# Row normalisation of the feed-forward part on ScalarE, with a reordered schedule for the layer stack

### What is the reference?

```python
for i in range(DEPTH):                      # DEPTH = 6
    x = attn_layer(shift_tokens(x), Wqkv[i], q_scale[i], k_scale[i], Wo[i]) + x   # 16 heads of 64, window 64
    x = ffn_layer(shift_tokens(x), ln_g[i], ln_b[i], W1[i], b1[i], W2[i], b2[i]) + x

def shift_tokens(t):                        # second half of the features comes from the row before
    a, s = jnp.split(t, 2, -1)
    s = jnp.pad(s, ((0, 0), (1, 0), (0, 0)))[:, :-1]
    return jnp.concatenate([a, s], -1)

def ffn_layer(x, g, bln, W1, b1, W2, b2):
    mu = x.mean(-1, keepdims=True)
    var = ((x - mu) ** 2).mean(-1, keepdims=True)
    xn = (x - mu) / jnp.sqrt(var + 1e-05) * g + bln
    hg = xn @ W1 + b1
    a, gate = jnp.split(hg, 2, -1)
    return a * jax.nn.gelu(gate, approximate=False) @ W2 + b2
```

### What was edited?

The four instructions that normalise the rows of a sample for the feed-forward part, (x - mean) * rstd, leave VectorE. ScalarE does them as Identity(x * scale + bias) with scale = rstd and bias = shift = -mean * rstd; GpSimd makes shift with two more small instructions. All four slot tables are new. In TensorE's table the order of the dense products is nearly the old one seen as a cycle (the first product for the values moves three places ahead, and the table starts at another point of the cycle); the pieces of attention (scores, turning, weighing) are put between other products than before. The waits of the pieces that are not shown are unchanged.

```diff
@@ -51,67 +51,70 @@
 BANK_USES = ("wo", "w2", "up", "qk", "v", "tr", "xt", "xnt", "gate")
 PAIR_WORK = ("mask", "invert", "low outputs", "exponentials", "move turned", "high outputs")
 PE_SLOTS = [
+    [("wo", 0, 2), ("qk", 2, 1)],
     [],
-    [("turn probs", 0, 5)],
-    [("gate", 2, 3)],
-    [("tr", 1, 1), ("scores", 0, 5), ("wo", 1, 2), ("qk", 4, 1), ("up", 0, 3), ("tr", 2, 1), ("weigh values", 0, 7),
-     ("scores", 0, 4), ("turn probs", 0, 6), ("tr", 3, 1), ("qk", 5, 1), ("up", 1, 3), ("tr", 4, 1),
-     ("scores", 0, 3), ("weigh values", 0, 6), ("qk", 6, 1), ("turn probs", 0, 5), ("up", 2, 3)],
-    [("qk", 7, 1), ("weigh values", 0, 6), ("scores", 0, 3), ("v", 0, 1), ("turn probs", 0, 5), ("w2", 0, 3),
-     ("scores", 0, 2), ("weigh values", 0, 5), ("turn probs", 0, 4), ("wo", 2, 2), ("w2_last", 0, 3), ("wo", 3, 2),
-     ("v", 1, 1), ("tr", 5, 1), ("v", 2, 1), ("v", 3, 1), ("xt", 0, 0), ("tr", 6, 1), ("weigh values", 0, 4),
-     ("scores", 0, 1), ("turn probs", 0, 3), ("tr", 7, 1), ("qk", 0, 0), ("turn probs", 0, 2),
-     ("weigh values", 0, 3), ("xnt", 0, 2), ("qk", 1, 0)],
-    [("scores", 0, 1), ("weigh values", 0, 3), ("wo", 0, 1), ("qk", 2, 0), ("turn probs", 0, 2), ("tr", 0, 0),
-     ("scores", 0, 0)],
-    [("weigh values", 0, 3), ("qk", 3, 0), ("gate", 0, 2)],
-    [("gate", 1, 2)],
+    [],
+    [("scores", 0, 6), ("weigh values", 0, 9), ("turn probs", 0, 8), ("tr", 0, 1), ("qk", 3, 1), ("gate", 0, 3),
+     ("scores", 0, 5), ("weigh values", 0, 8), ("gate", 1, 3), ("gate", 2, 3), ("turn probs", 0, 7), ("tr", 1, 1),
+     ("wo", 1, 2), ("qk", 4, 1), ("up", 0, 3), ("weigh values", 0, 7), ("scores", 0, 4), ("tr", 2, 1), ("tr", 3, 1),
+     ("turn probs", 0, 6), ("qk", 5, 1), ("up", 1, 3), ("tr", 4, 1), ("weigh values", 0, 6), ("scores", 0, 3),
+     ("turn probs", 0, 5), ("v", 0, 1), ("qk", 6, 1), ("up", 2, 3), ("turn probs", 0, 4), ("weigh values", 0, 5),
+     ("scores", 0, 2), ("qk", 7, 1)],
+    [("w2", 0, 3), ("wo", 2, 2), ("turn probs", 0, 4), ("weigh values", 0, 5), ("scores", 0, 2), ("w2_last", 0, 3),
+     ("wo", 3, 2), ("v", 1, 1), ("tr", 5, 1), ("v", 2, 1), ("v", 3, 1), ("xt", 0, 0), ("tr", 6, 1),
+     ("weigh values", 0, 4), ("scores", 0, 1), ("turn probs", 0, 3), ("tr", 7, 1), ("qk", 0, 0), ("xnt", 0, 2),
+     ("weigh values", 0, 3), ("qk", 1, 0), ("turn probs", 0, 2), ("scores", 0, 0)],
+    [],
+    [],
+    [],
 ]
 DVE_SLOTS = [
+    [("xt", 0, 1)],
+    [("mask", 0, 6), ("low outputs", 0, 9), ("xnt", 0, 3), ("scale queries", 1, 2), ("low outputs", 0, 8),
+     ("qk", 0, 1), ("invert", 0, 6), ("mask", 0, 5), ("qk", 1, 1), ("wo", 0, 2), ("low rows", 0, 3), ("qk", 2, 1),
+     ("invert", 0, 5), ("mask", 0, 4), ("low outputs", 0, 7), ("qk", 3, 1), ("gate", 0, 3), ("low outputs", 0, 6),
+     ("gate", 1, 3), ("gate", 2, 3), ("mask", 0, 3), ("wo", 1, 2), ("norm keys", 0, 1), ("invert", 0, 4),
+     ("qk", 4, 1), ("up", 0, 3), ("invert", 0, 3), ("mask", 0, 2), ("low outputs", 0, 5), ("low hidden", 0, 3),
+     ("qk", 5, 1), ("scale queries", 0, 1), ("invert", 0, 2), ("up", 1, 3), ("low outputs", 0, 4),
+     ("low hidden", 1, 3), ("mask", 0, 1), ("up", 2, 3), ("qk", 6, 1), ("mask", 0, 0), ("low outputs", 0, 3),
+     ("invert", 0, 1), ("qk", 7, 1)],
+    [("wo", 2, 2)],
+    [("low hidden", 2, 3)],
     [],
-    [("invert", 0, 7), ("xt", 0, 1), ("low outputs", 0, 9), ("mask", 0, 6), ("norm rows", 0, 3), ("qk", 0, 1),
-     ("invert", 0, 6), ("low outputs", 0, 8), ("xnt", 0, 3), ("mask", 0, 5), ("qk", 1, 1), ("wo", 0, 2),
-     ("low outputs", 0, 7), ("invert", 0, 5), ("low rows", 0, 3), ("qk", 2, 1), ("mask", 0, 4), ("qk", 3, 1),
-     ("gate", 0, 3), ("low outputs", 0, 6), ("gate", 1, 3), ("gate", 2, 3), ("mask", 0, 3), ("invert", 0, 4),
-     ("norm keys", 0, 1), ("wo", 1, 2), ("qk", 4, 1), ("up", 0, 3), ("invert", 0, 3), ("mask", 0, 2),
-     ("scale queries", 0, 1), ("low outputs", 0, 5), ("low hidden", 0, 3), ("qk", 5, 1), ("invert", 0, 2),
-     ("up", 1, 3), ("mask", 0, 1), ("low outputs", 0, 4), ("qk", 6, 1), ("up", 2, 3), ("low outputs", 0, 3),
-     ("invert", 0, 1), ("low hidden", 1, 3), ("mask", 0, 0), ("qk", 7, 1), ("low outputs", 0, 2)],
+    [("invert", 0, 4), ("low outputs", 0, 6), ("mask", 0, 3), ("add ffn", 0, 3), ("wo", 3, 2)],
     [],
-    [("low hidden", 2, 3), ("mask", 0, 1)],
-    [("wo", 2, 2), ("add ffn", 0, 3)],
-    [],
-    [("wo", 3, 2), ("norm keys", 1, 1), ("invert", 0, 5), ("row stats", 0, 2)],
-    [("scale queries", 1, 1)],
+    [("invert", 0, 5), ("norm keys", 1, 1), ("row stats", 0, 2)],
 ]
 ACT_SLOTS = [
...
+    [("norm rows", 0, 3), ("move turned", 0, 7), ("tr", 7, 2), ("high outputs", 0, 7), ("qk", 0, 1),
+     ("exponentials", 0, 5), ("move turned", 0, 6), ("qk", 1, 1), ("xnt", 0, 3), ("qk", 2, 1),
+     ("exponentials", 0, 4), ("move turned", 0, 5), ("high outputs", 0, 6), ("qk", 3, 1), ("tr", 0, 1),
+     ("high outputs", 0, 5), ("exponentials", 0, 3), ("move turned", 0, 4), ("tr", 1, 1), ("gelu", 0, 3),
+     ("qk", 4, 1), ("exponentials", 0, 2), ("high outputs", 0, 4), ("tr", 2, 1), ("move turned", 0, 3), ("up", 0, 3),
+     ("tr", 3, 1), ("qk", 5, 1), ("exponentials", 0, 1), ("high outputs", 0, 3), ("move turned", 0, 2)],
+    [("up", 1, 3), ("tr", 4, 1), ("qk", 6, 1), ("v", 0, 1), ("high outputs", 0, 3)],
+    [("exponentials", 0, 3), ("move turned", 0, 4), ("qk", 7, 1)],
+    [],
+    [("exponentials", 0, 5), ("up", 2, 3), ("high outputs", 0, 7), ("exponentials", 0, 4), ("v", 1, 1),
+     ("move turned", 0, 6), ("tr", 5, 1), ("v", 2, 1), ("v", 3, 1)],
+    [("xt", 0, 0), ("high outputs", 0, 7), ("tr", 6, 1)],
...
 POOL_SLOTS = [
...
+    [((16, 17), 3, 0)],
+    [((11, 12), 2, 0), ((17, 18), 3, 0), ("rotate", 6, 1)],
+    [("normalise", 0, 2), ("rotate", 7, 1), ("inverse norms", 1, 1)],
+    [((18, 19), 3, 0), ((6, 7), 1, 0)],
+    [("normalise", 0, 3), ("inverse deviation", 0, 2)],
+    [((12, 13), 2, 0), ("normalise", 0, 3), ((0, 1), 0, 0), ((19, 20), 3, 0), ("rope tables", 0, 0), ((7, 8), 1, 0),
+     ((20, 21), 3, 0), ((13, 14), 2, 0), ("rotate", 0, 0)],
+    [("normalise", 0, 4), ("rotate", 1, 0), ((8, 9), 1, 0), ((14, 15), 2, 0), ((1, 2), 0, 0), ("rotate", 2, 0),
+     ((21, 22), 3, 0), ("normalise", 0, 3), ((2, 3), 0, 0), ("rotate", 3, 0), ("inverse norms", 0, 0),
+     ("normalise", 0, 2), ((15, 16), 2, 0), ("rotate", 4, 0), ("normalise", 0, 1), ((3, 4), 0, 0), ((9, 10), 1, 0),
+     ((22, 23), 3, 0), ("rotate", 5, 0), ("normalise", 0, 0), ((10, 11), 1, 0), ((4, 5), 0, 0), ((23, 24), 3, 0),
+     ((5, 6), 0, 0), ((24, 25), 3, 0)],
...
@@ -160,6 +163,7 @@
     mv = sb("mv", [P, TILES, 2])
     rstd = sb("rstd", [P, TILES])
     vareps = sb("vareps", [P, TILES])
+    shift = sb("shift", [P, TILES])
     xnh = sb("xnh", [P, KD, SEQ], F32R)
     xnl = sb("xnl", [P, KD, SEQ], F32R)
     hid = sb("hid", [P, FT, SEQ])
@@ -604,18 +608,6 @@
                 mm = ve.bn_aggr(mv[:, t, :], bst[:, t].rearrange("p a b -> p (a b)"))
             mm.then_inc(mv_ready, 1)
 
-        def norm_rows(m):
-            dve.wait_ge(rstd_ready, m + 1)
-            if later(m):
-                dve.wait_ge(xnl_ready, m)
-            at = sample(m) * TILES * DIM
-            for t in range(TILES):
-                ve.tensor_scalar(xn[:, t, 0:P], y[:, bass.ds(at + t * DIM, P)], mv[:, t, 0:1], rstd[:, t:t + 1],
-                                 ALU.subtract, ALU.mult)
-                mm = ve.tensor_scalar(xn[:, t, P:2 * P], y[:, bass.ds(at + P, P)] if t else shifted[:], mv[:, t, 0:1],
-                                      rstd[:, t:t + 1], ALU.subtract, ALU.mult)
-            mm.then_inc(xn_ready, 1)
-
         def add_ffn(m):
             dve.wait_ge(w2_done, 3 * m + 3)
             ve.tensor_tensor(y_of(m), bank("w2", 0)[:], y_of(m), ALU.add).then_inc(y_summed, 1)
@@ -644,8 +636,6 @@
                         continue
                     elif what == "row stats":
                         row_stats(m)
-                    elif what == "norm rows":
-                        norm_rows(m)
                     elif what == "low rows":
                         low_rows(m)
                     elif what == "norm keys":
@@ -687,6 +677,18 @@
                 mm = sc.activation(probs[:, r % 2, c, :], probs[:, r % 2, c, :], ACT.Exp, bias=nbias[:, r, c:c + 1],
                                    scale=qsc[:, p, c:c + 1], accum_out=rsum[:, r, c:c + 1])
             mm.then_inc(exp_done, 1)
+
+        def norm_rows(m):
+            act.wait_ge(rstd_ready, m + 1)
+            if later(m):
+                act.wait_ge(xnl_ready, m)
+            at = sample(m) * TILES * DIM
+            for t in range(TILES):
+                sc.activation(xn[:, t, 0:P], y[:, bass.ds(at + t * DIM, P)], ACT.Identity, bias=shift[:, t:t + 1],
+                              scale=rstd[:, t:t + 1])
+                mm = sc.activation(xn[:, t, P:2 * P], y[:, bass.ds(at + P, P)] if t else shifted[:], ACT.Identity,
+                                   bias=shift[:, t:t + 1], scale=rstd[:, t:t + 1])
```

(39 more changed lines are left out.)

### What does the profiler show before the change?

One profiled execution on the slowest core, in us unless ns is written; L12 is line 12 of the kernel. 1 busy time (PEld: TensorE's weight loads), 2 busy tenths in 40 slices (PEclk: granted clock), 3 DMA queues, 4 the chain that ended last, 5 costly groups with the idle time before them and its releaser, 6 DMA issues. The chain is left out here.

```text
span 3357.8 us, 93821 instructions
## 1 busy us (share of the span) xinstructions
PE 3196.1 (95%) x29824; PEld 2729.2 (81%) x29824; DVE 2770.1 (82%) x9030; ACT 2489.2 (74%) x6927; POOL 2260.2 (67%) x2042
## 2 busy tenths in 40 slices
PE   7997999999999999999999999999999999879989
PEld 5775788888888888888888888888888888757769
DVE  6995788888888888888888888888888888669954
ACT  6884777777777777777777777777777777558952
POOL 6775665598756887568876679855788566456630
PEclk8998999999999999999999999999999999879999
DMA  2210000011000110001110001100011000010000
GB/s 70 61 35 25 9 6 8 14 32 40 15 9 4 36 35 26 9 4 33 35 29 5 8 24 41 32 5 8 23 39 32 8 4 5 31 41 21 14 4 23
DMA packets 36875, 75.81 MB, mean 23 GB/s; under 512 B 6096, under 2 KB 14112, under 8 KB 36736
## 3 DMA queue, kind: packets, MB, share of 16 engines
q0 software_dynamic: 12448, 41.96, 4.4%
q1 hardware_dynamic: 24288, 32.22, 2.8%
HBM read 54.25 MB, written 4.19 MB: 17 GB/s over the span
## 5 line engine op out<-in xcount | busy, mean ns | idle before, releaser
L853 POOL TENSOR_TENSOR qk_tok<-qk_tok,rot_tmp 128x512 f32<-128x512 f32 x384 | 499.1, 1300 | 539.9 <-DVE rot_tmp L515 538.9
L687 ACT ACTIVATE probs<-probs,nbias,qsc 128x128 f32<-128x128 f32 x1536 | 741.3, 488 | 48.3 <-DVE nbias L468 46.4
L256 PE MATMUL ps_mm<-wh,xth 128*128 128x512 f32 x1152 | 487.2, 423 | 10.5 <-DVE rot_tmp L515 7.2
L846 POOL TENSOR_TENSOR probs<-probs,rinv 128x512 f32<-128x512 f32 x384 | 411.7, 1072 | 75.2 <-DVE rinv L452 75.2
L258 PE MATMUL ps_mm<-wh,xtl 128*128 128x512 f32 x1152 | 456.3, 396 | 0.0
L257 PE MATMUL ps_mm<-wl,xth 128*128 128x512 f32 x1152 | 455.1, 395 | 0.0
L462 DVE CUSTOM_DVE_ANT_0 probs<-ps_sim,mask 128x128 f32<-128x128 f32 x1536 | 353.5, 286 | 74.6 <-issue 62.7
L707 ACT ACTIVATE squares<-ps_mm 128x512 f32<-128x512 f32 x384 | 230.3, 600 | 230.3 <-PE ps_mm L258 192.5
L256 PE MATMUL ps_mm<-xnh,wh 128*124 128x256 f32 (+1 forms) x1056 | 307.5, 291 | 7.9 <-DVE hid L552 4.6
L257 PE MATMUL ps_mm<-xnl,wh 128*124 128x256 f32 (+1 forms) x1056 | 297.7, 282 | 0.0
L258 PE MATMUL ps_mm<-xnh,wl 128*124 128x256 f32 (+1 forms) x1056 | 297.5, 282 | 0.0
(11 more groups left out here) (260 smaller groups left out, 10158.0 us busy)
## 6 DMA issues: line engine op xcount, KB each, us to landing
raw<-in_stack_w POOLq DMA_DIRECT2D x98, 256.0 KB, 3.0
ycur<-y SPq DMA_DIRECT2D x48, 256.0 KB, 2.3
raw<-in_stack_w POOLq DMA_DIRECT2D x20, 248.0 KB, 3.0
a_raw<-in_stack_w POOLq DMA_DIRECT2D x16, 256.0 KB, 3.0
shifted<-y SPq DMA_DIRECT2D x48, 56.0 KB, 1.9
c_raw_int<-in_ffn_w POOLq DMA_DIRECT2D x9, 256.0 KB, 3.0
y<-in_x SPq DMA_DIRECT2D x8, 256.0 KB, 2.8
a_c_in_tile<-in_ctx SPq DMA_DIRECT2D x8, 256.0 KB, 3.0
```

The lines of the kernel that those rows point to most:

```text
L256: pe.matmul(out, lhs_h, rhs_h, start=start, stop=False, **kw)
L687: mm = sc.activation(probs[:, r % 2, c, :], probs[:, r % 2, c, :], ACT.Exp, bias=nbias[:, r, c:c + 1], scale=qsc[:, p, c:c + 1], accum_out ...
L846: gp.tensor_tensor(probs[:, r % 2], probs[:, r % 2], rinv[:, r, :].unsqueeze(2).broadcast_to([P, BLOCKS, P]), ALU.mult).then_inc(normed, 1)
L853: gp.tensor_tensor(qk_tok[:, which, t, :], qk_tok[:, which, t, :], rot_tmp[:], ALU.add).then_inc(qk_rotated, 1)
```

### How long did it take before?

| | before |
|---|---|
| median time | 3354.72 us |
| time of the profiled execution | 3359.48 us |
| its span in the trace | 3357.8 us |
| TensorE busy | 3196.1 us, 95% |
| VectorE busy | 2770.1 us, 82% |
| ScalarE busy | 2489.2 us, 74% |
| GpSimd busy | 2260.2 us, 67% |

### What did the forecast say?

TensorE was taken to bound the stack, its waits worth at most about 28 us; some 8 us of these were to come back, fill and drain about as before: 3355 - 8 = 3347 us, range 3322 to 3378 us.

### Did it help?

The kernel needs nearly the same time, 0.24% more.

The changed kernel takes 3364.94 us (median of ten runs, 3360.39 to 3369.9), the kernel before 3355.55 us in the same comparison: a ratio of 1.0024, 95% interval 1.0015 to 1.0033. It is slower by some 9 us; 3347 us, 8 us faster, had been forecast. The time lies inside the forecast range, but on the other side of the kernel before.

A forecast was written before the change was run, and what follows sets the result against it.

The forecast's parts named there:

- Work off VectorE is not time off the end: Steady stack: TensorE is busy 495.64 of 500 us, so only what the change does to TensorE's waits counts.
- ScalarE has room: ScalarE gets four 128x128 activations, at most 2 us a step, and had 111 us idle in 500.
- the way to the other side: Late scale or bias from GpSimd holds ScalarE's in-order table; TensorE waits half a microsecond more in 48 steps: 3379 us.
- The most that any order could give back is 28 us, a third of it comes: TensorE's waits, 17.1 us in 1500, scaled to 2450 us of steady stack; a quarter to a third, some 8 us, returns.
- The cycle of dense products hardly changes: TensorE's order of dense products: hardly changed, so fill and drain stay about as before.
- which way this wait would go: TensorE's largest named wait, 7.0 us for normalised rows: ScalarE doing them first in its table may shorten or lengthen it.
- one of the four VectorE instructions at 614 ns: Row work leaving VectorE per step: one instruction of 614 ns and three taken at 346 ns, about 1.65 us.

### Why was the prediction wrong?

**The main cause.** The new orders bring TensorE to two places in every step before the other engines have freed its PSUM bank there: an ordinary step takes 53.95 us instead of 53.29, which is 15.9 us over 24 such steps; steps beside a load of weights give 4.9 us back. Of the 0.66 us, 0.37 lie ahead of the first output product of attention, at the head of TensorE's loop, and 0.22 around the sixth of the eight query and key projections. With only the cut of TensorE's loop moved by two pieces, its order unchanged, the kernel took 3358.87 us, no longer told apart from the kernel before (ratio 1.0002, 0.9992 to 1.0013), and an ordinary step 53.76: still 0.47 us longer than before, made up by the steps beside a load of weights. With GELU and its table loads left out, which shortens the chain behind the second place, it took 3346.52 us and an ordinary step 53.66. The engine move is not what makes these two places late: with the new orders kept and the rows back on VectorE both stay late, by 0.21 and 0.20 us.

**"Work off VectorE is not time off the end": right.** VectorE lost 71.6 us of work and nothing was gained in ordinary steps.

**"ScalarE has room": true of the average, and not enough.** The size was right (up to 2 us a step forecast, four activations of 485 to 494 ns measured), and so was the idle time. But an average does not say where the room is in an in-order queue. With the rows on ScalarE alone, in the old orders, the kernel took 3384.9 us (ratio 1.0084): the copy of the turned probabilities stood behind the activations, and TensorE waited 27.9 us for it over 46 waits. That is near the 3379 us of the way to the other side that I had named, half a microsecond of waiting per step, but by luck: there a late bias from GpSimd was to hold ScalarE, and in the run the bias was in time and the activations' own 1.56 us held it. In the changed kernel that wait is not in the list.

**"The most that any order could give back is 28 us, a third of it comes": the term of the sum that failed.** The forecast scaled the waits that the profile names, 17.1 us in 1500, as if a new order could only take from them. The named waits did fall, to 13.7, and the kernel became slower: in place of 8 us won, 15.9 us were lost in ordinary steps. New lateness came, and part of it is not named: the sixth projection starts 0.20 us late with no idle time shown, because the modelled end of the transposes ahead of it covers the gap. The sum should have been made from the start of one matmul to the start of the next. The Trainium skill, Perfetto Trace Analysis, Identifying the Most-Contended Engine, warns of the busy share: that of matmuls is not a good measure of how near TensorE is to its best. The traces agree: 53.30 us busy in a step of 53.30, while the shortest usual starts of its matmuls add up to 51.98, the floor of the step.

**"The cycle of dense products hardly changes": true, and beside the point.** The floor is the same, 51.96 against 51.98 us. What changed is what stands between the dense products. The table now begins with the first output product, so the loop's end falls between sixteen short score products and a product with three waits: for its bank, which VectorE's rotation of the first query projection frees, for the outputs' low part and for the weights. There the values of the last two are worked out at the loop's head, one behind the other, and the product starts 0.29 us after the rotation has ended; with the cut two pieces later it starts 0.13 us after. The rest of that lateness, 0.18 us, is the wait for the rotation. Starting the rotation sooner by putting the queries' scaling behind it cut this to 0.07 us and made the first gate product 0.27 us late, at 3365.09 us in all: VectorE has no slack in that stretch, where it stands idle for 0.08 of 8.15 us. At the second place, the new order turns probabilities behind the third gate product and not ahead of it, and ends that product 0.7 us later in the step. ScalarE's copy of these probabilities waits 1.22 us for them, GELU's table load stands behind that copy and starts 1.3 us later than before, the squares behind GELU end 0.9 us later, and the sixth projection is 0.20 us late. That the lateness hangs on ScalarE's chain through GELU the run without GELU shows; that TensorE's order around the gate products is what delays the chain is read from the traces alone.

**Rows on ScalarE pay where weights are loaded.** TensorE's wait for the normalised rows fell from 7.0 to 2.0 us in 1500. The forecast left open which way this wait would go, and took one of the four VectorE instructions at 614 ns. That is the mean of two kinds. Of the 192 in the kernel before, 181 take at most 0.62 us, nearly all of them about 0.34; 11 take 1.31 to 1.45 us, each while GpSimd splits newly loaded weights and ending 0.08 us after that, and TensorE's waits for the rows beside a load come behind such an instruction. One of them, start and length in us:

```profile
1587.75 1.45 DVE L615 TENSOR_SCALAR xn<-shifted,mv,rstd 128x128 f32<-128x128 f32 x1
1587.82 1.30 POOL L802 TENSOR_TENSOR wl<-raw,wh 128x512 fp32r<-128x512 f32 x1
```

On ScalarE the longest of the four took 0.51 us. With the new orders kept and the rows back on VectorE the kernel took 3400.84 us, and the steps beside a load of weights 56.10 us instead of 54.53. So the move alone costs 28 us and the orders alone 43 (3400.84 against 3358.07): neither does without the other as they were placed, and together they cost 9.

What stays open: the 0.06 us ahead of the last part of the W2 product was not tried by itself, nor was an order with the three gate products together, which would need other tables moved with it; and with the move alone, or the orders alone, the rows were tried at one place each.

### What carries over to other kernels?

Where TensorE is near its limit, judge a new order by the time from one matmul's start to the next, not by busy time or by named waits, and ask of every product moved who frees its bank, and how long before. Cut a loop among or behind dense products, as the kernel before and the run with the moved cut do, not ahead of a product with several waits on values that the loop's head has to work out: that cost 0.19 us a step here. Room on an in-order engine is room only behind work that nothing waits for: four activations of 0.49 us cost 28 us in the old orders, and in the new ones the kernel was some 35 us faster with the rows on ScalarE than on VectorE.

### What did the runs show of the hardware?

- A wait that ends late made the register work of the waits behind it late as well. The same product began 0.29 us after its releaser at the head of a loop and 0.13 us after it inside the loop.
- The compare-and-branch of TensorE's loop shows 208 ns (median of 44), and cost nothing in the kernel before: there it falls among gate products, and no product there is late.
- Identity with a per-row scale and bias on 128x128 takes ScalarE 485 to 494 ns and came among exponentials without a table load: ScalarE's loads in the stack are 95 in both kernels (48 for GELU, 47 behind it), 1.28 us each.
- A row instruction of VectorE on 128x128, all in SBUF, takes about 0.34 us by itself (158 without a GpSimd instruction beside them, none over 0.35) and took 1.31 to 1.45 us in 11 cases beside a GpSimd instruction of 1.3 us that splits weights, ending 0.08 us after it. Why is not shown.
